# Inverse roots of variances: a GpSimd power operation in place of a ScalarE square root and four VectorE operations

## The edit

A column block of the constants holds -0.5. GpSimd raises variance + eps to that power in one operation, directly into the destination. The root steps leave ScalarE and join GpSimd's orders at the same letters; the four VectorE operations of `inverse` go, and only its wait stays. The early load of ScalarE's exponential table reads a constant and waits for no root.

```diff
+    c[:, C_POWER:C_ALL] = -0.5
...
-            def root(kind):
-                def step(q):
-                    act.wait_ge(s_var[kind], q + 1)
-                    nc.scalar.activation(SM[:, 3, QT * q:QT * (q + 1)], SM[:, 2, QT * q:QT * (q + 1)], ACT.Sqrt).then_inc(s_dev[kind], 1)
-                return step
...
-            follow(BEFORE_ATTENTION, {"p": copy_tokens, "a": root("token"), "c": root("row"), "e": root("batch"),
-                                      "f": norm("batch", H), "g": to_int_range(0, QT)})
+            act.wait_ge(s_const_in, 16)
+            follow(BEFORE_ATTENTION, {"p": copy_tokens, "f": norm("batch", H), "g": to_int_range(0, QT)})
...
-            act.wait_ge(s_dev["batch"], TILES // QT)
-            nc.scalar.activation(R[:, 9, 0, 0:1], SM[:, 3, 0:1], ACT.Exp).then_inc(s_exp_loaded, 1)
+            nc.scalar.activation(R[:, 9, 0, 0:1], CO[:, C_VALID:C_VALID + 1], ACT.Exp).then_inc(s_exp_loaded, 1)
...
-            follow(AFTER_ATTENTION, {"e": root("batch2"), "f": norm("batch2", X), "g": to_int_range(TILES // QT, QT - POOL_TILES),
-                                     "t": take_turned_out, "o": root("row2"), "y": take_turned_rows})
+            follow(AFTER_ATTENTION, {"f": norm("batch2", X), "g": to_int_range(TILES // QT, QT - POOL_TILES),
+                                     "t": take_turned_out, "y": take_turned_rows})
...
+            def inverse_root(kind, dst):
+                def step(q):
+                    pool.wait_ge(s_var[kind], q + 1)
+                    pool.tensor_tensor(SM[:, dst, QT * q:QT * (q + 1)], SM[:, 2, QT * q:QT * (q + 1)],
+                                       const(C_POWER, QT), ALU.pow).then_inc(s_dev[kind], 1)
+                return step
...
-            follow(BEFORE_ATTENTION, {"p": add_bias, "w": ternary, "v": lay_ones})
+            pool.wait_ge(s_const_in, 16)
+            follow(BEFORE_ATTENTION, {"p": add_bias, "w": ternary, "v": lay_ones, "a": inverse_root("token", 8),
+                                      "c": inverse_root("row", 7), "e": inverse_root("batch", 8)})
             rounds(POOL_ROUND, {"spread": spread, "spread_low": spread_low, "centre": centre}, lambda n: pool.Fori(0, n))
-            follow(AFTER_ATTENTION, {"g": to_int_range})
+            follow(AFTER_ATTENTION, {"e": inverse_root("batch2", 8), "g": to_int_range, "o": inverse_root("row2", 8)})
...
-            def inverse(kind, q, dst):
-
-                c2, c3, c4, c5 = (part(col(i), q) for i in (2, 3, 4, 5))
-                dve.wait_ge(s_var[kind], q + 1)
+            def inverse(kind, q):
+                step.wait()
                 dve.wait_ge(s_dev[kind], q + 1)
-                step(v.reciprocal(c4, c3))
-                step(v.scalar_tensor_tensor(c5, c4, -0.5, c4, ALU.mult, ALU.mult))
-                step(v.tensor_tensor(c5, c5, c2, ALU.mult))
-                step(v.scalar_tensor_tensor(part(col(dst), q), c5, 1.5, c4, ALU.add, ALU.mult))
```

More of the change, by code:

```diff
@@ L39 @@
 C_HMASK = C_ROW + P
-C_ALL = C_HMASK + GD
+C_POWER = C_HMASK + GD
+C_ALL = C_POWER + 16
 def constants():
@@ L987, in tokens @@
             def tokens(q):
-                inverse("token", q, 8)
+                inverse("token", q)
                 for t in tiles_of(q):
@@ L998, in normed_squares @@
             def normed_squares(q):
-                inverse("row", q, 7)
+                inverse("row", q)
                 step(v.tensor_tensor(part(col(0), q), part(VAR, q), part(col(7), q), ALU.mult))
@@ L1010, in row_and_batch_factors @@
             def row_and_batch_factors(q):
-                inverse("batch", q, 8)
+                inverse("batch", q)
                 step(v.tensor_tensor(part(col(8), q), part(col(8), q), part(col(7), q), ALU.mult))
@@ L1096, in out_factors @@
             def out_factors(q):
-                inverse("batch2", q, 8)
+                inverse("batch2", q)
                 factors("batch2", q, part(col(7), q))
@@ L1108, in norm_rows @@
             def norm_rows(q):
-                inverse("row2", q, 8)
+                inverse("row2", q)
                 for t in tiles_of(q):
```

## The computation

```python
x = einsum(patches, W) + b
h = (x - mean(x)) * rsqrt(var(x) + 1e-5) * gamma + beta           # "token"
n = (h - mean(h)) / sqrt(var(h) + 1e-5)                           # "row"
def bitlinear(x, w):                                              # mean and variance over a whole sequence
    x_norm = (x - mu) * rsqrt(var + 1e-5)                         # "batch" (q, k, v), "batch2" (w_o)
    return act_quant(x_norm) @ weight_quant(w).T
h = h + bitlinear(attention(bitlinear(n, w_q), ...), w_o)
m = (h - mean(h)) / sqrt(var(h) + 1e-5)                           # "row2"
h = h + experts(m)
```

## Where the time went without the edit

| what | value |
|---|---|
| median of three runs | 629.85 us (626.9 to 630.38) |
| the profiled execution, its span | 628.7 us |
| TensorE matmul busy | 480.8 us (76%) |
| VectorE busy | 320.7 us (51%) |
| ScalarE busy | 196.1 us (31%) |
| GpSimd busy | 235.5 us (37%) |
| roots on ScalarE (L661) | 20, from 27.8 to 263.5 us |
| share of the chain that ended last: TensorE, VectorE | 60%, 29% |

### Its profile

One profiled execution on the slowest core, in us unless ns is written; L12 is line 12 of the kernel. 1 busy time (PEld: TensorE's weight loads), 2 busy tenths in 40 slices (PEclk: granted clock), 3 DMA queues, 4 the chain that ended last, 5 costly groups with the idle time before them and its releaser, 6 DMA issues.

```text
span 628.7 us, 11028 instructions
## 1 busy us (share of the span) xinstructions
PE 480.8 (76%) x3204; PEld 362.6 (58%) x3205; DVE 320.7 (51%) x832; ACT 196.1 (31%) x545; POOL 235.5 (37%) x302
## 2 busy tenths in 40 slices
PE   6970016888885622950689999999999999999992
PEld 5860005777775511850556666666666767667661
DVE  0599878999999689639512222222222222222220
ACT  1210464545452262220023333333333333333320
POOL 1329505767664020003523333333333333333321
PEclk9995558999998655555599999999999999999998
DMA  8588000000000441295011121221111221221110
GB/s 298 147 315 348 0 1 2 2 3 0 0 1 1 135 134 34 73 247 174 1 33 28 26 33 29 32 32 31 25 33 28 33 33 30 33 33 28 26 14 0
DMA packets 25172, 38.94 MB, mean 62 GB/s; under 512 B 3228, under 2 KB 19228, under 8 KB 24892
## 3 DMA queue, kind: packets, MB, share of 16 engines
q1 hardware_dynamic: 18044, 29.85, 14.2%
q0 software_dynamic: 7104, 8.79, 8.5%
HBM read 30.63 MB, written 8.91 MB: 63 GB/s over the span
## 4 chain that ended last, share of the span: by engine, by line
PE 60%; DVE 29%; issue 4%; ACT 4%; POOL 2%; DMA 1%; DVEq 1%; ACTq 0%; SPq 0%; POOLq 0%
PE PS L622 20%; PE PS L605 20%; PE PS L613 5%; PE PS L429 5%; DVE W L1070 4%; PE PS L561 2%; DVE ST L908 2%; ACT X L669 2%; DVE W L1046 2%; DVE W L1052 2%; DVE W L1036 2%; DVE W L1042 2%; PE PS L596 1%; PE PS L585 1%; DVE SM L943 1%
## 5 line engine op out<-in xcount | busy, mean ns | idle before, releaser
L622 PE MATMUL PS<-W,HT 128*128 x592 | 134.0, 379 | 2.4 <-ACT HT L754 2.4
L605 PE MATMUL PS<-W,XGT 128*128 x296 | 133.3, 593 | 0.6 <-ACT XGT L747 0.6
L754 ACT ACTIVATE HT<-PS,B 128x128 f32<-128x128 f32 x296 | 80.3, 382 | 149.3 <-PE PS L613 149.3
L865 POOL DMA_INDIRECT out<-Y,SIDX x37 | 58.9, 1593 | 164.6 <-issue 134.2
L622 PEld LDWEIGHTS PS<-W,HT 128*128 128x128 f32 x592 | 109.7, 190 | 16.5 <-issue 3.2
L1223 DVE COPY QI<-PS 128x512 f32<-128x512 f32 x74 | 47.7, 686 | 127.3 <-PE PS L605 127.3
L605 PEld LDWEIGHTS PS<-W,XGT 128*128 128x128 f32 x296 | 53.3, 190 | 53.9 <-issue 53.9
L1230 DVE TENSOR_TENSOR Y<-PS,B 128x256 f32<-128x256 f32 x37 | 15.7, 425 | 99.0 <-PE PS L622 99.0
L784 POOL TENSOR_SCALAR W<-W,CO 128x512 bf16<-128x512 bf16 x64 | 43.2, 693 | 39.1 <-ACT W L708 39.1
L856 POOL DMA_INDIRECT XG<-normed_rows,SIDX x37 | 37.4, 1011 | 29.6 <-POOL SIDX L853 29.6
L747 ACT ACTIVATE XGT<-PS 128x256 f32<-128x256 f32 x37 | 14.2, 383 | 92.1 <-PE PS L596 92.1
(11 more groups left out here) (168 smaller groups left out, 696.3 us busy)
## 6 DMA issues: line engine op xcount, KB each, us to landing
W<-in_w SPq DMA_DIRECT2D x16, 1024.0 KB, 11.6
W<-in_xp SPq DMA_DIRECT2D x16, 320.0 KB, 2.9
normed_rows<-X SPq DMA_DIRECT2D x4, 512.0 KB, 2.9
out<-H SPq DMA_DIRECT2D x4, 480.0 KB, 7.7
W<-in_attn_w SPq DMA_DIRECT2D x1, 1024.0 KB, 9.5
B<-in_b SPq DMA_DIRECT2D x1, 1024.0 KB, 18.6
W<-in_wt SPq DMA_DIRECT2D x1, 640.0 KB, 4.0
XG<-normed_rows,SIDX POOLq DMA_INDIRECT x37, 2.8
```

What stands on the lines that cost most here:

```text
L605: last = mm(PS[1 + 2 * u + half][:, :], XGT[:, u, k, :], W1[:, e, k, half * 512:(half + 1) * 512], start=k == 0, stop=k == KC - 1)
L622: last = mm(PS[7][:, 0:D], HT[:, h, :], W2[:, e, h, :], start=h == 0, stop=h == HC - 1)
L754: last = nc.scalar.activation(HT[:, h, :], PS[5 + h // 4][:, (h % 4) * P:(h % 4 + 1) * P], ACT.Relu, bias=B1[:, bass.ds(e * HC + h, 1)])
L865: pool.indirect_dma_start(out_rows, bass.IndirectOffsetOnAxis(ap=SIDX[:, 1, u:u + 1], axis=0), Y[:, u, :], None, bounds_check=B * NP - 1, ...
```

## Measured

Change in run time: -0.99%.

The kernel after the change took 622.7 us (median of 4 runs, 622.0 to 623.1), against 629.8 us before (4 runs, 626.9 to 630.4). The ratio is 0.9901, with a 95% interval of 0.9875 to 0.9927. It is faster by 7.1 us, or 1.0%. A page or a timeline shows one execution; a time is the median of several.

A forecast was written before the change was run, and what follows sets the result against it. VectorE was taken as the bound up to 95 us, TensorE in the expert stage from 310 us. Gains of 8 + 3 + 2 us less losses of 3.5 + 3 us gave about 6 us net: 624 us, range 617 to 633.

The forecast's parts named there:

- the relief of VectorE: Roots before and after attention: VectorE saves 0.80 us per chain root, about 8 us before and some 3 us after.
- the power operation: GpSimd's power of 128x4 at each root: 0.5 to 1 us, mostly hidden, exposed about six times, losing 3 to 4 us.
- The stall behind GpSimd's weight operations: Before attention: weight operations wait for the second batch root, the last group's power operations queue behind them; 3 us lost.
- The held operation of 4.52 us: L1002 before attention, begun with GpSimd's long weight operation, would now come before it; some 2 us saved.
- The way to the slower side: Power operation takes 3 us or more, twelve or so exposed waits outweigh VectorE's saving; about 645 us; slower given 0.17.

The follow-up runs named there:

- the run in which the variance started 0.03 us first and was held all the same: Kernel after the change, with ScalarE's square root and four VectorE operations restored for the eight roots behind attention only; 625.56 us.

## Looking back

### Why the prediction was right, and where its terms were off

**The time and the direction were right: 622.7 us, where 624 us was forecast and 617 to 633 us was the range.** The main cause of the gain is that VectorE, which is the bound in front of attention and in parts behind it, no longer makes the reciprocal and the three Newton operations of each of the 20 roots. With those four operations put back as dead work, and the roots still on GpSimd, the kernel took 632.45 us: all 7.1 us of the gain were gone, and 2.5 us more. So the relief of VectorE was worth 9.8 us where 11 us (8 in front of attention, 3 behind) was forecast. The move of the root from ScalarE to GpSimd by itself cost 2.5 us, where the forecast had 4.5 us (3.5 for the power operation, 3 for a stall, 2 given back). At the router's first turn of the rows the same comparison gives 10.1 us for the relief and 3.4 us for the move, 6.7 us net. So both sides were put too high by about 1 to 2 us, and the difference hid it: the mechanism was right, and that the sum came so close is in part luck. (The forecast's terms as stated make 6.5 us, which it called about 6.)

**The relief of VectorE was put at 8 us in front of attention, ten roots of 0.80 us, and 3 us behind it.** By the leads of the changed kernel, place by place, nine of the twelve roots in front are on the chain, 7.2 us: the first two give nothing (the second group's token norm starts at 36.52 us for 36.56 us), and the last is swallowed by a wait for ScalarE. With the four operations put back, attention started 5.8 us later (100.34 for 94.51 us), of which some 1.5 us are a hold by GpSimd, and the stage from there to the router took 4.3 us more. With the old roots put back behind attention alone, the kernel took 625.6 us (623.9 to 626.5), and the stretch from the last attention output to the router 39.63 us, for 37.64 us with the change and 40.01 us before it: 2.0 to 2.4 us, a little less than the 3 us.

**The power operation was put at 0.5 to 1 us, exposed six times, 3.5 us in all.** It takes 1.00 us, the top of that. With every power operation made twice the kernel took 633.7 us, 11.0 us more for 20 doses of 1.00 us (7.9 us of it in front of attention). That is the price of a second microsecond, not of the first, which took the place of ScalarE's root and its hand-over; the first is not priced by itself, only within the 2.5 us of the move. What the doses do show is that the forecast counted too little: only the places where VectorE waits at once. In front of attention the power operations also push back GpSimd's other work, and VectorE later waits for that. Where an awaited root stands alone, as at 248 us, the new way took 1.36 us from variance to use and the old one 1.31 us, so nothing is gained there.

**The stall behind GpSimd's weight operations was put at 3 us; VectorE's wait there was 3.78 us.** The step was right, and too small. The lead fell from 6.8 to 3.4 us although VectorE was spared two more roots on the way, 1.6 us, so this stretch cost 5.0 us. What the forecast left out is that GpSimd is a near bound of its own there. With six of the ten weight operations moved behind the next root, that wait went, but the last batch root got one of 3.54 us, attention started only 1.4 us sooner, and the time was 623.4 us (618.5 to 625.1), not told apart from 622.7 us.

**The held operation of 4.52 us was to give 2 us back. By the leads it gave 1.9 us, but in another manner.** That operation itself passed in 0.65 us. A later variance was then held until the end of the same GpSimd operation (5.17 us), so the lead of 6.0 us fell to 3.5 us, of which two roots are 1.6 us. Together the lines give the sum in front of attention: 7.2 us for nine roots, 1.9 us for the hold and 5.0 us lost in the queue make 4.1 us, where the lead is 4.2 us. What counts is how much VectorE gets done under that operation of 7.1 us, and this hangs on a narrow margin: VectorE's second row variance started 0.03 us ahead of it and passed. With the GpSimd operation begun 0.37 us sooner the same variance was held for 7.17 us, attention started 2.35 us later, and the kernel took 626.1 us (622.3 to 627.7). With it begun 0.49 us later the variance passed again (attention 0.55 us later, 623.3 us, 621.1 to 624.8). So some 2.4 us of the 4.2 us by which attention starts sooner rest on this order, while the forecast looked only at the first held operation. The Trainium skill (SBUF — State Buffer, section "SBUF: two separate sides") says that VectorE and GpSimd share one pair of ports as an exclusive lock, and that of a GpSimd operation and a VectorE operation in a two-port mode or with two inputs from SBUF, the one that starts first has it for its whole length. The hold that ends at 56.08 us, with the GpSimd operation (56.04 us), agrees with that. The hold of 4.52 us in the kernel before does not: it ended at 53.10 us, while the GpSimd operation ran from 48.57 to 55.67 us. Nor does the run in which the variance started 0.03 us first and was held all the same; there the measurement decides, and the start that a timeline shows is not a safe sign of who has the lock.

**TensorE's clock was not in the sum.** The two profiles differ by 8.4 to 8.5 us, but the work is ahead by only 6.7 us when TensorE begins to turn the rows for the router. From there on the code is the same. Windows of the kernel before, in the router's stage, and of the kernel after, there and at the last tile (sum of the stretch, busy time of PE, PEld, DVE, ACT and POOL with the number of instructions, granted clock, DMA share, GB/s):

```profile
254.00:262.00 8.00, 7.50 (x40) 6.30 (x40) 5.29 (x20) 2.12 (x5) 0.00 (x0) 0.50 0.20 68
```

```profile
255.00:262.00 7.00, 6.75 (x45) 6.28 (x44) 3.07 (x13) 2.28 (x4) 1.01 (x1) 0.74 0.25 80
...
603.00:609.00 6.00, 5.22 (x16) 4.13 (x16) 0.00 (x0) 0.64 (x3) 1.03 (x2) 0.72 0.01 0
```

The same eight transposes, before and after:

```profile
265.85 1.95 PE L549 MATMUL PS<-CO,X 128*128 128x128 f32 x8
```

```profile
257.63 1.07 PE L551 MATMUL PS<-CO,X 128*128 128x128 f32 x8
```

TensorE was about as busy in both, but before, the clock stayed at its lower level (0.50, or 1.2 GHz), and after, it stood at the upper one (2.4 GHz) for some 3 us; eight transposes took 1.07 us in place of 1.95 us. This gave 2.3 us. Two small shifts, the second in the warming matmuls ahead of the expert tiles, whose result nothing reads, gave 1.0 us more. At the very end, after the same pause of 2.44 us, the clock fell under the last tile, whose 16 matmuls took 5.40 us where they had taken 3.72 us: 1.7 us back. The net is 1.7 us (2.32 + 1.04 - 1.68), and with the 6.7 us it makes the 8.4 us between the profiles. Whether the clock was raised in that place hangs on when the earlier work falls; it was not tried by itself, so why it rose after the change and not before stays open. The clock is in the medians too. The four runs after the change had a mean clock of 0.875 to 0.877 and took 622.0 to 623.1 us; most runs of the kernel before had 0.867 or less, but six had 0.875, and these took 626.6 to 628.3 us. So at a like mean clock the change gave some 5 us, an estimate from these two groups, and the rest of the 7.1 us came with the clock, which the forecast had not counted. In the run with the weight operations split, the mean clock lay between 0.869 and 0.885 and the time between 625.1 and 618.5 us, so a kernel whose attention starts 1.4 us sooner could not be told from its neighbour by the time.

**The way to the slower side** was a power operation of 3 us or more, twelve times exposed, with 645 us. It takes 1.00 us, and the forecast for this case was not tested; its own terms (12 waits of 3 us and the stall of 3 us against 13 us gained) would give some 656 us. At 2.00 us, made twice, the kernel was already 0.7% slower than before (ratio 1.0071, 1.0047 to 1.0095). On a straight line between 7.1 us faster at 1.00 us and 11.0 us more at 2.00 us the gain would be gone at some 1.6 us for one power operation; that is an estimate.

### What to carry to other kernels

Taking small dependent operations off the engine that is the bound pays for those that lie on its chain (of 20 roots of 0.80 us, 16 us, some 10 us showed here), while moving them to another engine costs more than their visible waits: the new engine runs its steps in order, and everything behind them moves too. To price the two apart, put the removed operations back as dead work and leave the moved one where it is; here that gave 9.8 us for the relief and 2.5 us for the move. Before such a move, go through that engine's order and ask what stands ahead of each new step; moving the block that stands in the way only helps if no later step then stands behind it. Where VectorE and GpSimd both work in SBUF, look for VectorE instructions of a few elements that take microseconds, and ask what VectorE could do under the operation that holds them, since half a microsecond in the start of one can decide over two.

### What the runs showed of the hardware that was not expected

- GpSimd's power operation on 128x4 float32 takes 1.00 us, against 0.22 us for a small GpSimd copy in the same stage, and a second one directly behind it takes 1.00 us again. It slows to 1.38 us where VectorE is at work on large tiles beside it (231.76, 241.19 us).
- A GpSimd operation of 7.10 us on one float32 input of 128x2048 holds VectorE's small operations for up to 7.17 us. Statistics (BATCH_NORM_STATS2) begun under it took their usual 1.40 us for four as long as nothing ahead of them was held; begun behind a held variance, they took 3.09 us and ended with the GpSimd operation. In every one of the eight profiles VectorE's next instruction behind the held one begins 4.45 to 4.46 us after the GpSimd operation does (48.57 to 53.02 us before, 48.94 to 53.40 us after). In the kernel before, the held operation also ended there; in the others it ended only with the GpSimd operation, and so did the instructions that had begun meanwhile. Why is open.
- The same variance, started 0.03 us ahead of that operation, was free in one run (0.17 us) and held for 7.16 us in another.
- The mean clock of TensorE differed between runs of one and the same kernel (0.869 to 0.885 with the split weight operations), with 6.6 us between its fastest and slowest run. Attention, the same instructions in all eight profiles, took 112.5 to 113.7 us from its first spread of V to its last output on VectorE.
